# Refining the reciprocal roots of two layer norms on VectorE instead of GpSimd

### What does this kernel compute?

```python
def _layernorm(x, axis=-1, eps=1e-05):
    m = jnp.mean(x, axis=axis, keepdims=True)
    v = jnp.var(x, axis=axis, keepdims=True)
    return (x - m) / jnp.sqrt(v + eps)
...
x = x + _L0_xattn_ref(_layernorm(x), ctx_1024, W, b)             # attention to 77 rows of context
x = x + _L0_ffn_ref(_layernorm(x), w_router, w1, b1, w2, b2)     # 8 experts, top 2, GELU, hidden 1024
x = x + _L1_xattn_ref(ctx_1024, ctx_1024, _layernorm(x), ...)    # attention with q, k, v and output weights
x = x + _L1_ffn_ref(_layernorm(x), w_gate, w_up, w_down)         # relu(g)**2 * u, integer activations, ternary weights
```

### Which lines change?

VectorE runs the three Newton rounds and the offset right behind its guess, ten operations with a wait for its own result between them; multiplication and addition are joined in one operation, where GpSimd used two. The two semaphores that handed the guess to GpSimd are gone, and GpSimd's part of a step is only its scatters. The arithmetic of the rounds is the same.

```diff
@@ GpSimd, merged stage
-            def newton(which_, done):
-                y, minus_half, t, off = (nt3[which_][:, n, :] for n in (1, 2, 3, 4))
-                for _ in range(3):
-                    step(g.tensor_tensor(t, y, y, ALU.mult))
-                    step(g.tensor_tensor(t, t, minus_half, ALU.mult))
-                    step(g.tensor_scalar(t, t, 1.5, None, ALU.add))
-                    step(g.tensor_tensor(y, y, t, ALU.mult))
-                step(g.tensor_tensor(t, y, mv3[which_][:, :, 0], ALU.mult))
-                g.tensor_scalar(off, t, -1.0, None, ALU.mult).then_inc(done, 1)
...
             for n in range(STEPS):
                 if 0 < n <= NBLK:
                     scattered(n - 1)
-                if unit_at(n, 1) is not None:
-                    pool.wait_ge(ln3_guess, unit_at(n, 1) + 1)
-                    newton(0, ln3_rstd)
-                if unit_at(n, 4) is not None:
-                    pool.wait_ge(ln4_guess, unit_at(n, 4) + 1)
-                    newton(1, ln4_rstd)
                 o.clear()
@@ VectorE, stats(src, which_, done)
-                v.tensor_scalar(y.bitcast(I32), t.bitcast(I32), -1.0, float(0x5F3759DF), ALU.mult, ALU.add)\
-                 .then_inc(done, 1)
+                step(v.tensor_scalar(y.bitcast(I32), t.bitcast(I32), -1.0, float(0x5F3759DF), ALU.mult, ALU.add))
+                off = nt3[which_][:, 4, :]
+                for _ in range(3):
+                    step(v.tensor_tensor(t, y, y, ALU.mult))
+                    step(v.tensor_tensor(t, t, minus_half, ALU.mult))
+                    step(v.scalar_tensor_tensor(y, t, 1.5, y, ALU.add, ALU.mult))
+                v.scalar_tensor_tensor(off, mv3[which_][:, :, 0], -1.0, y, ALU.mult, ALU.mult).then_inc(done, 1)
...
-                stats(xe[k % 3], 0, ln3_guess)
+                stats(xe[k % 3], 0, ln3_rstd)
...
-                stats(xe[k % 3], 1, ln4_guess)
+                stats(xe[k % 3], 1, ln4_rstd)
```

More of the change, by code:

```diff
@@ L267, in build @@
         x1_in, xqT_made, hqT_made, out_done = (pair(n) for n in ("x1_in", "xqT_made", "hqT_made", "out_done"))
[L268 to L271, removed]
+        ln3_rstd, ln3, xT3_mm, xT3_made, score3_mm, score3_max, probs3 = (
+            sem(n) for n in ("ln3_rstd", "ln3", "xT3_mm", "xT3_made", "score3_mm", "score3_max", "probs3"))
+        probsT3_mm, probsT3, attn3_mm, x3_made, ln4_rstd, ln4, xq_made = (
+            sem(n) for n in ("probsT3_mm", "probsT3", "attn3_mm", "x3_made", "ln4_rstd", "ln4", "xq_made"))
         gate_mm, up_mm, relu_made, relu2_made, h_made, h_scale, h_round, hq_made, down_mm, xo_made = (
```

### What did one profiled run look like?

The page is one execution under the profiler, slowest core; times in us unless marked ns, Lnnn a source line. Parts: engine busy times, 40 slices in busy tenths (PEclk is TensorE's granted clock), DMA queues, the critical chain, the costliest instruction groups (busy, mean ns, idle before and its releaser), DMA issues.

```text
span 1038.2 us, 18268 instructions
## 1 busy us (share of the span) xinstructions
PE 788.9 (76%) x5270; PEld 612.9 (59%) x5270; DVE 619.8 (60%) x1766; ACT 469.8 (45%) x930; POOL 322.6 (31%) x435
## 2 busy tenths in 40 slices
PE   6567766774248888878989989899899998847442
PEld 4356655553237776766767778678687786633111
DVE  2467777776734433345456867767667777653632
ACT  3235444443312222223335575655665756555452
POOL 0004666666722222224232422423223233220100
PEclk9755555555559999998999999989999999965666
DMA  5144444544483323333233535345344443312121
GB/s 186 41 132 156 148 156 163 162 159 141 127 164 54 51 41 51 53 51 69 39 67 58 93 53 91 70 68 96 65 83 73 77 94 57 72 42 51 31 51 40
DMA packets 157122, 90.16 MB, mean 87 GB/s; under 512 B 104818, under 2 KB 152429, under 8 KB 157037
## 3 DMA queue, kind: packets, MB, share of 16 engines
q1 hardware_dynamic: 141645, 69.08, 27.2%
q0 software_dynamic: 14304, 18.92, 10.8%
q10 hardware_dynamic: 1088, 1.09, 0.4%
HBM read 35.45 MB, written 31.31 MB: 64 GB/s over the span
## 4 chain that ended last, share of the span: by engine, by line
PE 29%; DVE 26%; DMA 14%; issue 11%; ACT 10%; POOL 7%; SPq 3%; DVEq 0%; ACTq 0%; POOLq 0%
PE ps L1188 27%; DMA x_rows<-by,meta 6%; DMA b_row<-in_L_ffn_b 5%; ACT xn L679 3%; POOL x_rows L597 2%; DVE rows L901 2%; PE ps L1191 2%; DVE hh L1132 2%; DVE hm L1140 2%; DVE stat L835 1%; DVE hidl L1061 1%; ACT hh L796 1%; DVE xa L888 1%; ACT hq L801 1%; DVE by L1044 1%
## 5 line engine op out<-in xcount | busy, mean ns | idle before, releaser
L597 POOL DMA_INDIRECT x_rows<-by,meta x78 | 129.6, 1662 | 371.0 <-DVE by L1049 323.0
L756 ACT ACTIVATE hid<-ps,bcols 128x256 f32<-128x256 f32 x312 | 129.6, 472 | 212.4 <-PE ps L1188 108.5
L1188 PE MATMUL ps<-bxT,w1h 128*128 128x256 f16 x1248 | 209.4, 275 | 16.1 <-DMA bxT<-sent 8.8
L1188 PE MATMUL ps<-w2h,hidh 128*128 x624 | 175.5, 281 | 39.4 <-DVE hidl L1061 37.9
L1188 PE MATMUL ps<-w2h,hidl 128*128 x624 | 174.7, 280 | 0.0
L1188 PE MATMUL ps<-w2l,hidh 128*128 x624 | 174.7, 280 | 0.0
L1188 PE MATMUL ps<-bxT,w1l 128*128 128x256 f16 x624 | 171.3, 274 | 0.0
L1188 PEld LDWEIGHTS ps<-bxT,w1h 128*128 x1248 | 122.0, 98 | 37.9 <-issue 18.2
L1061 DVE TENSOR_TENSOR hidl<-hid,hidh 128x512 f16<-128x512 f32 x156 | 108.0, 692 | 5.3
L1188 PEld LDWEIGHTS ps<-w2h,hidh 128*128 128x128 f16 x624 | 62.5, 100 | 67.7 <-issue 58.3
L1059 DVE CAST hidh<-hid 128x512 f16<-128x512 f32 x156 | 67.7, 434 | 27.9 <-ACT hid L756 27.4
(11 more groups left out here) (209 smaller groups left out, 1330.0 us busy)
## 6 DMA issues: line engine op xcount, KB each, us to landing
stage<-in_L_ffn_w SPq DMA_DIRECT2D x32, 512.0 KB, 4.0
b_row<-in_L_ffn_b SPq DMA_DIRECT2D x39, 128.0 KB, 3.1
xa<-in_x SPq DMA_DIRECT2D x8, 512.0 KB, 3.9
x_rows<-xa SPq DMA_DIRECT2D x8, 512.0 KB, 2.9
xe<-x_rows SPq DMA_DIRECT2D x8, 512.0 KB, 4.8
out<-xe SPq DMA_DIRECT2D x8, 512.0 KB, 3.2
sent<-zrow SPq DMA_DIRECT2D x5, 265.0 KB, 8.2
x_rows<-by,meta POOLq DMA_INDIRECT x78, 4.0
```

What stands on the lines that cost most here:

```text
L597: g.indirect_dma_start(x1_rows, bass.IndirectOffsetOnAxis(tail_ids(meta[:], U32)[:, h, :], 0), by[:, h, :], None, compute_op=ALU.add).then ...
L756: last = a.activation(hid[nth % 2][:, c, :], ps[:, nth % 3, c * BLK:(c + 1) * BLK], ACT.Gelu_apprx_tanh, bias=bcols[:, bass.ds(e * KH + (3 ...
L1188: return nc.tensor.matmul(out_, lhsT, rhs, start=first, stop=last)
```

### How long did it take before?

| | before |
|---|---|
| median of 3 runs | 1039.75 us (1037.64 to 1041.21) |
| profiled execution | 1039.94 us, span 1038.2 us |
| TensorE busy | 788.9 us, 76% |
| VectorE busy | 619.8 us, 60% |
| ScalarE busy | 469.8 us, 45% |
| GpSimd busy | 322.6 us, 31% |

### What did the forecast say?

TensorE was taken as nearly always busy from 470 to 940 us. Six dense units +7, first unit +1.5, tail -2, -1 and -1 sum to +4.5 us: 1044 us, range 1031 to 1054.

### Faster or slower?

Change in run time: +0.83%.

| | before | after |
|---|---|---|
| median of 20 runs | 1036.52 us | 1045.18 us |
| lowest and highest | 1031.16, 1042.53 | 1039.88, 1049.69 |
| profiled execution (span) | 1039.94 us (1038.2) | 1045.99 us (1044.2) |

The ratio after to before is 1.0083, 95% interval 1.0064 to 1.0102. The times of before were taken again on the same chip. Against their median the change costs 8.7 us; 4.5 us was forecast, and 1044 us for the time.

The account below looks back on a forecast made before the run.

Parts of the forecast that it names:

- the factor's gain: Dense part, two norms per step: ScalarE's 3.3 us wait for GpSimd's factors; rows forecast 0.6 us later, not 3.3 earlier.
- The ten operations' price: Ten refinement operations per norm on VectorE: 1.95 us, read from the first stage; 31 us of VectorE work over sixteen norms.
- TensorE's delay per unit: Dense part: narrow products follow delayed splits, transposes 2.2 us later, about 1 us absorbed next step, +1.2 us per unit.
- The tail: Without expert blocks: about -2 us at last unit's first norm, -1 at its second, -1 from GpSimd's freed scatters.
- The sum: Whole kernel: dense part's losses and tail's gains together give +4.5 us, 1044 us.
- The other side: Delayed splits hide in VectorE's and ScalarE's slack: about 1026 us; faster by over 0.3% given 0.25.

### Why was the prediction right, and where it was short?

**The main cause.** The change makes the kernel slower (1045.18 against 1036.52 us, ratio 1.0083) because both refinements, ten operations and 1.93 us each, stand on VectorE ahead of the splits of the hidden values into two float16 halves, which TensorE's narrow products wait for. Together they lengthen TensorE's stall there from 1.0 us or less to between 4.0 and 4.2, and behind it the granted clock is at 0.5 for up to 6.9 us. The second norm's refinement buys nothing there, since its factors are needed only about 12 us later. Three runs bear this out. With only the first norm's refinement on VectorE the kernel took 1034.73 us (ratio 0.9986, interval 0.9964 to 1.0007), no slower than before. With only the second norm's it took 1044.20 us (1.0059, 1.0030 to 1.0087). With both, and 30 matmuls without use in the stall, the splits were as late as in the change but the clock behind it stayed at 2.4 GHz, and the kernel took 1037.76 us (0.9989, 0.9956 to 1.0022).

**What the loss is made of.** Units at the same granted clock tell the two parts apart. In the dense part a unit without low clock takes 64.2 us in the kernel before (two units), and 64.9 to 65.0 in the change with the matmuls in its stall (three): about 0.7 us is the lateness of the splits. Without these matmuls the mean over four units is 65.5 us before and 66.8 after, at a mean clock of 0.98 and 0.95. So of the +1.3 us per unit the other 0.6, an estimate from these single traces, is the lower clock.

**What takes the factor's gain away: right.** The prediction said that GpSimd's late factors hold ScalarE for 3.3 us, but that without them ScalarE would be held by VectorE's delayed splits: rows 0.6 us later, not 3.3 earlier. They start 0.3 us later after the change, measured from the second norm's statistics. The prediction put VectorE's delay at the splits at 3.9 us, two times 1.95; it is 3.75 (12.24 us from those statistics to the first split's second half, against 8.49).

**The ten operations' price: right.** Read off the same operations in the first stage as 1.95 us, it is 1.93 in the merged stage (586.78 to 588.71, 594.18 to 596.11). An operation on four elements per partition lasts 0.16 us. The Trainium skill, "VectorE: DVE Perf Modes", section on the fixed extra latency per instruction, says that VectorE's operations on operands in SBUF pay a fixed cost each; the 0.16 us for so few elements agrees.

**TensorE's delay per unit: the path right, one term missing, the size partly luck.** The prediction had the transposes 2.2 us late, 1 us of that absorbed by waits in the next step, and 1.2 left. They are 3.1 us late, and 1.5 us is absorbed, by the kernel before's wait for a GELU in the next step. The term that was missing from the sum is the clock behind the stall. At the full clock the narrow products end 3.3 us after the last split's data are there (602.74 to 606.02 in the run with the useless matmuls); by that, an estimate, the change's would end at 604.0 instead of 605.2, so 1.2 us of the 3.1 is the clock and 1.9 the splits. Over a whole unit the forecast +1.2 us is near the measured +1.3, but that is partly luck: the lateness that the forecast meant is worth about 0.7, and the clock makes up the rest.

**The tail: wrong.** The last units and GpSimd's freed scatters were to give back 4 us, 2 of them at the last unit's first norm and 1 at its second. There ScalarE's longest wait for factors did fall from 5.5 to 4.1 us, TensorE's for the rows behind it from 5.7 to 3.7, and ScalarE's wait of 1.1 us for the second norm's factors is gone. But from the sixth unit's maxima to the eighth's the time fell by only 0.3 us (109.1 to 108.8), and behind the eighth's, where no norm is left, it rose by 1.1 (62.8 to 63.9): 171.9 us before and 172.7 after. Why the shorter waits aren't seen in the time is not settled; most of the tail runs at the lower clock (mean 0.59 before and 0.65 after from 920 us on), and no run isolated it.

**The sum.** The forecast of +4.5 us was about +8.5 in the dense part and -4 in the tail. Measured from the first norm of the merged stage on, the profiled executions have +8.2 up to the sixth unit's maxima and +0.8 behind, 9.0 in all, and the medians +8.7. So the dense part came out as forecast and the tail's term is what halved the cost. That the time itself, 1045.18 us, lies so near the forecast 1044 is luck: the forecast started from 1039.75 us, the median of three runs, and the median of twenty is 1036.52.

**The other side.** The alternative was that the splits' delay hides in slack and about 14 us come back. It doesn't hide: ten spare operations beside GpSimd's own refinement made the kernel 1.6% slower (1051.92 us). Nor is there room behind the splits. There the same refinements cost more, 1051.43 us (1.0151), because the delay then reaches the next step's GELUs, and TensorE stops for 2.1 us in the next wide products, with nearly 11 us of low clock behind the stop. What refinement costs at all is shown by leaving it out on both engines, in a kernel whose result is then less exact: 1015.04 us, 22 to 23 us less than before and 30 less than after. That is more than the 14 us of the alternative, which left out TensorE's wait for the next step's GELU.

**What stays open.** Whether the two halves of the change add up is not clear. By whole times they give -0.14% and +0.59%, together +0.45, against +0.83 for both, and the intervals of the halves, 0.2 to 0.3 either way, nearly cover the difference. By the units of one trace each the first norm alone gave -0.65 us and the second alone +0.4, against +1.3 for both. The clock has no fixed price either: the kernel with the first norm alone has the same mean clock (0.95) over the four middle units as the full change and is 2 us per unit shorter (64.8 against 66.8), and matmuls in its stall, which raised its clock to 0.97, changed a unit by 0.15 us only, though the whole kernel took 1029.77 instead of 1034.73 us. A reading that fits, but that no run singled out, is that low clock is paid for only where the work under it is not waiting for another engine anyway. No run held the clock in the kernel before: the matmuls put into it left its time at 1.0003 and its clock at 0.97. Its own units at a clock of 1.00 suggest, as an estimate, about 1.2 us per unit (65.5 to 64.2).

### What carries over to other kernels?

What an operation costs on a faster engine depends on where it stands in that engine's order: ask for every piece when its result is needed, and what waits behind it. Here one norm's factor was needed at once and about paid for its place (ratio 0.9986 by itself); the other's was needed 12 us later and only pushed the splits (1.0059 by itself). And price a longer stall of TensorE with what follows it: look at the granted clock behind stalls of that length, for the products behind it may run at half rate, as the 48 narrow products here did for 6.9 us. Then compare pieces of equal clock, to see what the wait costs without it.

### What did the runs show that was not expected?

- 30 matmuls per unit, put into TensorE's stall, whose results nobody reads made the changed kernel faster (ratio 0.9989 against 1.0083, 1037.76 against 1045.18 us), with the mean granted clock in the dense part at 0.99 instead of 0.95.
- A stop does not fix the low stretch behind it. Behind the changed kernel's five stops of 4.0 to 4.2 us the clock was low for about 7 us in three units and for about 3.5 in two; behind stops of 2.3 us (first norm alone) for about 3.5 in all five; and the kernel before, with the same waits of 1.5 to 1.8 us in each unit, had a low stretch in two of its four periods and none in the others.
- Moving VectorE's 3.9 us from ahead of the splits to behind them cost about 0.6% more and not less (1051.43 against 1045.18 us), with the same operations.
